# First layer norm by pairs, x before the down weights, half of the score masks through ScalarE and GpSimd, and the end in pieces

## What was changed

1. Layer norm 1 is done by pairs of tiles; its reciprocal square root starts from ScalarE's Sqrt and VectorE's reciprocal, followed by one Newton step, where it was a bit trick and three Newton steps. All four tiles are normalised on VectorE. The first gate and up products run by pairs of tiles. ScalarE loads the Sqrt table first and the Silu table later. The first third of the up weights is converted on GpSimd, and the masks are built behind the layer norm.
2. The second half of x is loaded ahead of the down weights.
3. The upper half of the scores is copied from PSUM by ScalarE and multiplied with the mask in SBUF by GpSimd.
4. The last h, its rounding and its down product are done in two halves, and the last two tiles are added and stored one by one.
5. The lists of all engines have a new order, PSUM banks are assigned anew, and 26 and 2 products of zeros are run instead of 34 and 6.

```diff
-WARM = (34, 6)
+WARM = (26, 2)
...
+            load_x(1)
             sp.dma_start(wd[:, :, :].bitcast(I32), w_down.rearrange("(k p) n -> p k n", p=P)).then_inc(w_down_loaded, 16)
-            load_x(1)
...
-                    for i in range(2):
+                    for i in range(2 - h):
...
+                for t in (2, 3):
+                    sp.wait_ge(res_done, b * N_DN + (6 + t))
+                    sp.dma_start(out_t[1, :, t], xr[:, 1, t]).then_inc(x_stored[1], 16)
...
+            def mask_high(b, n):
+                pool.wait_ge(high_copied, b * N_CH + (n + 1))
+                own = half_scores(n, 2)
+                nc.gpsimd.tensor_tensor(own, own, causal[:, :].unsqueeze(1).unsqueeze(1).broadcast_to([P, 2, 4, P]),
+                                        ALU.mult).then_inc(high_masked, 1)
...
+            def root_of(b, i):
+                pair = slice(2 * i, 2 * i + 2)
+                act.wait_ge(first_var, 2 * b + i + 1)
+                nc.scalar.activation(root[:, pair], var_eps[:, pair], ACT.Sqrt).then_inc(first_root, 1)
...
+            def hi_of_last_h(split, b, i):
+                if split:
+                    tok = slice(i * PAIR, i * PAIR + PAIR)
+                    act.wait_ge(h_done, b * N_H + (N_GU + i + 2))
+                    nc.scalar.activation(hT16[:, 1, KF - 1, 0, tok], h32[:, 1, tok], ACT.Copy).then_inc(h_hi_done, 1)
...
+            def copy_high(b, n):
+                act.wait_ge(s_done, b * N_CH + (n + 1))
+                if n > 1:
+                    act.wait_ge(pv_done, b * N_CH + (n - 1))
+                nc.scalar.activation(half_scores(n, 2), pair_of_banks(SC_BANK[n], 2), ACT.Copy).then_inc(high_copied, 1)
...
                 elu_parts(split, b, 0, 0)
                 elu_parts(split, b, 0, 1)
                 even_q(b, 0, 0)
+                elu_parts(split, b, 0, 2)
+                even_q(b, 0, 1)
+                elu_parts(split, b, 0, 3)
                 copy_xt(split, b, 4, 0)
-                elu_parts(split, b, 0, 2)
                 copy_xt(split, b, 4, 1)
-                elu_parts(split, b, 0, 3)
-                even_q(b, 0, 1)
...
-            def mask_high(b, n):
-                dve.wait_ge(s_done, b * N_CH + (n + 1))
-                if n > 1:
-                    dve.wait_ge(pv_done, b * N_CH + (n - 1))
-                nc.vector.tensor_tensor(half_scores(n, 2), pair_of_banks(SC_BANK[n], 2),
-                                        causal[:, :].unsqueeze(1).unsqueeze(1).broadcast_to([P, 2, 4, P]),
-                                        ALU.mult).then_inc(high_masked, 1)
...
-                ln_stats(b, 1)
-                newton_rstd(b, 1)
-                ln_apply(b, 1, 0)
+                first_ln_stats(b)
+                first_ln_apply(b)
+                second_ln_apply(b)
+                lo_of_xt(split, b, 1, 0)
                 if split:
-                    up16(1)
-                lo_of_xt(split, b, 1, 0)
+                    masks()
                 lo_of_xt(split, b, 1, 1)
...
                 transpose_xn(b, 1, 0)
+                keep_clock(4, WARM[1])
+                first_gate(split, b, 0)
                 transpose_xn(b, 1, 1)
-                keep_clock(4, WARM[1])
-                gate(split, b, 0)
-                up(split, b, 0)
+                first_up(split, b, 0)
+                first_gate(split, b, 1)
+                first_up(split, b, 1)
...
-                pe.wait_ge(high_masked, b * N_CH + 1)
+                pe.wait_ge(high_copied, b * N_CH + 1)
                 score(b, 1)
```

More of the change, by code:

```diff
@@ L38 @@
 NL = len(LIMITS)
[L41 to L55, removed]
+XT_BANK = ((0, 2), (6, 7), (7, 3), (0, 5), (6, 5), (5, 7))
+GATE_BANK = (1, 4, 6, 0, 1, 0, 1, 0, 7, 1, 5, 1, 0, 3, 5, 0, 6, 0, 6, 5, 1, 6, 1, 3)
+UP_BANK = (3, 5, 7, 2, 3, 2, 3, 6, 2, 3, 6, 2, 2, 6, 7, 1, 4, 1, 4, 0, 7, 4, 2, 6)
+DOWN_BANK = ((4, 5), (0, 4), (2, 3), (0, 5))
+QK_BANK = ((5, 6, 1, 3), (7, 6, 2, 6))
+V_BANK = ((7, 2), (7, 2))
+KT_BANK = ((4, 6), (3, 7))
+RT_BANK = ((2, 0), (6, 5))
+OUT_BANK = ((4, 7), (7, 4))
+ST_BANK = (2, 0)
+DEN_BANK = (6, 1)
+SC_BANK = ((0, 1, 3, 4), (0, 1, 3, 4), (0, 1, 3, 4), (0, 1, 3, 4), (2, 3, 5, 6), (2, 3, 4, 5), (1, 2, 3, 4), (0,
     1, 2, 3))
-NUM_BANK = (5, 6, 5, 6, 7, 6, 4, 0)
-CHECK_BANK = 5
-WARM = (34, 6)
+NUM_BANK = (5, 7, 5, 1, 0, 7, 4, 1)
+CHECK_BANK = 7
+WARM = (26, 2)
 NS = 2 * KF
 N_LN = 6
-N_XN = 2 * N_LN - 1
+N_XN = 2 * N_LN
+N_LATER = N_LN - 1
 N_GU = 2 * NS
-N_DN = 8
+N_H = N_GU + 1
+N_DN = 9
 N_CH = 2 * T
@@ L140, in build @@
         rstd = sb("rstd", [P, T])
-        guess = sb("guess", [P, 2, T])
+        guess = sb("guess", [P, T])
         square = sb("square", [P, T])
         product_v = sb("product_v", [P, T])
-        shift = sb("shift", [P, T])
+        root = sb("root", [P, T])
         silu = sb("silu", [P, 2, HALF])
@@ L669, in lo_of_w, with sums_of_stats @@
                                                op0=ALU.mult, op1=ALU.subtract).then_inc(split_ready, 1)
+            def sums_of_stats(own_t):
+                mean_e, dev_e, mean_o, dev_o = (stats[:, own_t, i] for i in (1, 2, 4, 5))
+                nc.vector.tensor_tensor(mean2[:, own_t], mean_e, mean_o, ALU.add)
+                nc.vector.tensor_tensor(gap[:, own_t], mean_e, mean_o, ALU.subtract)
+                return nc.vector.scalar_tensor_tensor(out=dev[:, own_t], in0=dev_e, scalar=E * LN_EPS, in1=dev_o,
+                                                      op0=ALU.add, op1=ALU.add)
@@ new lines, in means, with variances @@
+            def means(own_t):
+                nc.vector.tensor_scalar(mean[:, own_t], mean2[:, own_t], 0.5, None, ALU.mult)
+                return nc.vector.scalar_tensor_tensor(out=gap2[:, own_t], in0=gap[:, own_t],
+                                                      scalar=0.25 / (XN_UP * XN_UP), in1=gap[:, own_t],
+                                                      op0=ALU.mult, op1=ALU.mult)
+            def variances(own_t):
+                return nc.vector.scalar_tensor_tensor(out=var_eps[:, own_t], in0=dev[:, own_t],
+                                                      scalar=1.0 / (E * XN_UP * XN_UP), in1=gap2[:, own_t],
+                                                      op0=ALU.mult, op1=ALU.add)
@@ new lines, in squares, with products, rstds @@
+            def squares(own_t):
+                return nc.vector.scalar_tensor_tensor(out=square[:, own_t], in0=guess[:, own_t], scalar=-0.5,
+                                                      in1=guess[:, own_t], op0=ALU.mult, op1=ALU.mult)
+            def products(own_t):
+                return nc.vector.tensor_tensor(product_v[:, own_t], square[:, own_t], var_eps[:, own_t], ALU.mult)
+            def rstds(own_t):
+                return nc.vector.scalar_tensor_tensor(out=rstd[:, own_t], in0=product_v[:, own_t], scalar=1.5,
+                                                      in1=guess[:, own_t], op0=ALU.add, op1=ALU.mult)
@@ L677, in ln_stats @@
                 for t in range(T):
-                    if at < 3 and t % 2 == 0:
+                    if at == 2 and t % 2 == 0:
                         dve.wait_ge(x_loaded[h][t // 2], 16 * (b + 1))
@@ L681, in ln_stats @@
                 last.then_inc(stats_done, 1)
-                up = XN_UP
-                own(stats_done, b * N_LN + at)
-                mean_e, dev_e, mean_o, dev_o = (stats[:, :, i] for i in (1, 2, 4, 5))
-                nc.vector.tensor_tensor(mean2[:, :], mean_e, mean_o, ALU.add)
-                nc.vector.tensor_tensor(gap[:, :], mean_e, mean_o, ALU.subtract)
-                nc.vector.scalar_tensor_tensor(out=dev[:, :], in0=dev_e, scalar=E * LN_EPS, in1=dev_o,
-                                               op0=ALU.add, op1=ALU.add).then_inc(sums_done, 1)
@@ L698, in newton_rstd @@
-            def newton_rstd(b, at):
-                step = 9 * (b * N_NEWTON + at - 1)
-                def done(instruction):
-                    nonlocal step
-                    instruction.then_inc(newton_steps, 1)
-                    step += 1
-                    dve.wait_ge(newton_steps, step)
-                own(var_ready, b * N_LN + at)
-                done(nc.vector.tensor_scalar(guess[:, 0].bitcast(I32), var_eps[:, :].bitcast(I32), -0.5, RSQRT_MAGIC,
-                                             ALU.mult, ALU.add))
-                for i in range(3):
-                    now = guess[:, i % 2]
-                    done(nc.vector.scalar_tensor_tensor(out=square[:, :], in0=now, scalar=-0.5, in1=now,
-                                                        op0=ALU.mult, op1=ALU.mult))
-                    done(nc.vector.tensor_tensor(product_v[:, :], square[:, :], var_eps[:, :], ALU.mult))
-                    last = nc.vector.scalar_tensor_tensor(out=rstd[:, :] if i == 2 else guess[:, (i + 1) % 2],
-                                                          in0=product_v[:, :], scalar=1.5, in1=now,
-                                                          op0=ALU.add, op1=ALU.mult)
```

(162 more changed lines are left out.)

485 lines of the change are left out of this document (248 added, 237 removed).

## What the kernel has to compute

```python
x = x + 0.5 * ffn(layernorm(x))       # ffn: (silu(y wg^T) * (y wu^T)) wd^T, hidden 768, int32 weights / 127
x = x + attn(layernorm(x))            # 16 heads of 16
x = x + 0.5 * ffn(layernorm(x))
# attn: q', k' = elu(q) + 1, elu(k) + 1
#       out = q' . cumsum(k' v^T) / (q' . cumsum(k') + 1e-6), then @ out_w + out_b
```

## Baseline

| what | value |
|---|---|
| time, median of 3 runs (lowest to highest) | 149.64 us (148.78 to 150.12) |
| the profiled execution's own time | 149.19 us |
| its span | 147.1 us on the slowest core |
| TensorE (PE) busy | 133.0 us, 90% |
| VectorE (DVE) busy | 116.4 us, 79% |
| ScalarE (ACT) busy | 70.2 us, 48% |
| GpSimd (POOL) busy | 56.6 us, 38% |
| granted TensorE clock by core | 0.97 to 0.99 |

### Profiler output for the unedited kernel

How to read it: one execution, slowest core, us unless ns; L and a number is a source line. 1 busy time by engine, 2 the same in 40 slices (tenths; PEclk the granted TensorE clock), 3 DMA queues, 4 the chain that set the end, 5 groups by cost and what they waited for, 6 DMA issues and landing times.

```text
span 147.1 us, 3310 instructions; the slowest of 8 cores (144.0 to 147.2 us)
## 1 busy us (share of the span) xinstructions
PE 133.0 (90%) x1290; PEld 84.8 (58%) x1290; DVE 116.4 (79%) x240; ACT 70.2 (48%) x120; POOL 56.6 (38%) x77
## 2 busy tenths in 40 slices
PE   6999996999999994899989999889999999999820
PEld 2345454764667662458567778667654666556510
DVE  7965899859965989979598986997859968996540
ACT  4165546834576469735991423113245463354300
POOL 2006964403984058650251192223144660353000
PEclk9999999999999999779999999999999999999995
DMA  4989870000000000000000000000000000130022
GB/s 139 202 251 277 160 260 1 0 0 0 0 4 2 0 0 2 4 0 0 0 4 0 7 4 0 4 0 4 4 0 0 0 0 0 53 94 0 0 76 82
DMA packets 4819, 6.02 MB, mean 41 GB/s; under 512 B 448, under 2 KB 3776, under 8 KB 4800
## 3 DMA queue, kind: packets, MB, share of 16 engines
q1 hardware_dynamic: 4800, 5.77, 14.6%
HBM read 4.72 MB, written 1.05 MB: 39 GB/s over the span
## 4 chain that ended last, share of the span: by engine, by line
PE 72%; DVE 7%; DMA 7%; SPq 6%; issue 3%; ACT 1%; DVEq 0%
PE ps L1092 25%; PE ps L1156 14%; PE ps L1135 11%; DMA bo<-b_out 7%; PE ps L1242 6%; PE ps L1266 5%; PE ps L1113 3%; PE ps L1260 3%; PE ps L1204 2%; SPq L290 2%; DVE xn L735 2%; DVE scores L814 2%; PE ps L1194 1%; DVE scores L806 1%; PE ps L1215 1%
## 5 line engine op out<-in xcount | busy, mean ns | idle before, releaser
L367 POOL TENSOR_TENSOR hT<-h,hT 128x512 f16<-128x512 f32 x19 | 22.1, 1166 | 23.1 <-ACT hT L480 22.5
L1156 PE MATMUL ps<-wd,hT 128*128 128x256 f16 x192 | 24.7, 273 | 1.3 <-DVE hT L764 1.2
L1135 PE MATMUL ps<-xT,wg 128*128 128x512 f16 x96 | 24.7, 379 | 0.0
L1092 PE MATMUL ps<-xT,wu 128*128 128x512 f16 x96 | 24.6, 379 | 0.0
L1156 PEld LDWEIGHTS ps<-wd,hT 128*128 128x128 f16 x192 | 18.6, 98 | 8.1 <-DVE hT L764 1.7
L755 DVE SCALAR_TENSOR_TENSOR h<-ps,silu 128x512 f32<-128x512 f32 x24 | 16.3, 686 | 8.8 <-PE ps L1092 5.9
L480 ACT ACTIVATE hT<-h 128x512 f16<-128x512 f32 x24 | 15.1, 628 | 16.1 <-DVE h L755 16.1
L473 ACT ACTIVATE silu<-ps 128x512 f32<-128x512 f32 x24 | 14.3, 595 | 14.0 <-PE ps L1135 13.9
L1092 PEld LDWEIGHTS ps<-xT,wu 128*128 128x128 f16 x96 | 9.4, 98 | 8.9
L1092 PE MATMUL ps<-xT,wqkv 128*128 128x512 f16 x48 | 12.1, 390 | 2.6 <-DVE xT L744 2.6
L735 DVE TENSOR_SCALAR xn<-xr,mean,rstd 128x256 f32<-128x256 f32 x22 | 14.0, 687 | 0.5 <-POOL rstd L340 0.5
(11 more groups left out here) (105 smaller groups left out, 212.1 us busy)
## 6 DMA issues: line engine op xcount, KB each, us to landing
xr<-x SPq DMA_DIRECT2D x4, 256.0 KB, 6.8
out<-xr SPq DMA_DIRECT2D x4, 256.0 KB, 3.4
wg<-w_gate SPq DMA_DIRECT2D x3, 256.0 KB, 7.3
wu<-w_up SPq DMA_DIRECT2D x3, 256.0 KB, 7.5
wd<-w_down SPq DMA_DIRECT2D x1, 768.0 KB, 10.9
wqkv<-w_qkv SPq DMA_DIRECT2D x1, 768.0 KB, 11.4
wo<-w_out SPq DMA_DIRECT2D x1, 256.0 KB, 11.4
bv<-b_v SPq DMA_DIRECT2D x1, 128.0 KB, 10.0
```

The costliest lines, as they stand in the source:

```text
L367: nc.gpsimd.tensor_tensor(hT16[:, s // KF, s % KF, 1, :], h32[:, n % 2, :], hT16[:, s // KF, s % KF, 0, :], ALU.subtract).then_inc(h_lo_do ...
L1092: last = nc.tensor.matmul(dst, stationary, moving, start=(i == 0), stop=(i == len(terms) - 1))
L1135: last = nc.tensor.matmul(ps[:, GATE_BANK[n], :], stationary, moving, start=(i == 0), stop=(i == len(terms) - 1))
L1156: last = nc.tensor.matmul(dst, part, (wd16 if split else wd)[:, k, :], start=(k == 0 and r == 0 and t % 2 == 0), stop=(k == KF - 1), skip_ ...
```

## Forecast, written ahead of the run

The prediction took TensorE to bound most of the kernel, so that its idle time and the two ends count. It summed 149.6 - 1.3 - 2.3 - 0.6 + 0.6 - 0.6 = 145.4 us, range 142.8 to 148.6 us.

## Timing with the edit

New time over old: 1.032, so slower.

| kernel | time, median (lowest to highest) | ratio to before, 95% interval |
|---|---|---|
| before, same chip | 149.88 us (148.78 to 151.53) | 1 |
| changed | 153.94 us (153.28 to 154.50) | 1.032 (1.028 to 1.036) |

The change makes the kernel slower by about 4.1 us.

A forecast was written before the change was run, and what follows sets the result against it.

The forecast's parts named there:

- The start: At the start: masks built behind the first layer norm and a square root with one Newton step by pairs; 1.3 us less.
- The second half of x ahead of the down weights: TensorE's 2.3 us wait for the normalised second half goes once x loads ahead of the down weights; 2.3 us less.
- The wait of 2.6 us for xT stays: TensorE's wait for xT: unchanged, as ScalarE still has all first-half elu parts and xT copies now stand behind them.
- The masks: In attention: VectorE loses 9.7 us of masks, 0.6 us less; ScalarE copies and GpSimd masks not hidden, 0.6 us more.
- The tail in halves: At the tail: the last h, its rounding and the last store overlap in halves; 0.6 us less.
- The rival: In attention: longer scores-to-values way shows in all eight chunks, 8.8 us, about 153.6 us; slower by over 1%: chance 0.08.

## Review

### Why the prediction was wrong

The prediction was 145.4 us, with 142.8 to 148.6 us as its range; the kernel took 153.94 us. The loss has one main cause, which the prediction had put at nothing. But even with that cause taken away the kernel took 149.9 us and not 145.4, so the gains that were forecast failed to come as well.

**The main cause.** VectorE can stand still while GpSimd works on SBUF, and the new order put one such pair right where TensorE waits. GpSimd's addition of the output bias to the second half of x (2.35 us) begins 0.2 us before VectorE's last step on the transposed keys (kT) of the first half. kT then takes 2.69 us instead of 0.68 us, TensorE waits 2.4 us, and its granted clock is 1.2 instead of 2.4 GHz for 3.4 to 6.8 us from within this wait on. (The kernel before also lost the clock here, for 3.4 us on seven of eight cores, with a wait of 2.6 us for xT, the transposed tokens.) With nothing changed but this addition put behind kT, the kernel took 150.9 us instead of 153.9 us. With GpSimd's clears of the value tile v_tok moved away from VectorE's conversions of the up weights as well, it took 149.9 us beside 150.4 us of the kernel before (ratio 0.995, 0.990 to 1.001). With these two collisions gone the loss against before is gone. Of the two, the clears alone gave 0.9 us, which is within the noise (1.021 to 1.034, against 1.028 to 1.036 of the changed kernel).

The Trainium skill, page "SBUF — State Buffer", section "Who interferes with whom", states that a VectorE instruction with two SBUF inputs contends with a GpSimd instruction that reads SBUF, and that copies, casts and tensor-scalar steps in a two-port mode contend with any; "the other fully blocks (not throttle)". This case's traces agree: kT has two SBUF inputs and took 2.69 us; the conversions took 3.16 us beside clears that only write, and 0.75 us without them; VectorE's masks, with one input in PSUM, took about 1.2 us in all kernels.

Step by step:

- *The start, 1.3 us less through a shorter first layer norm.* Missed. The first normalised tile comes 1.55 us earlier on the slowest core (7.26 instead of 8.81 us), but the products of the second slice start no earlier: at 14.0 to 15.0 us on the eight cores, where it was 13.9 to 15.5 us. By pairs of tiles, TensorE waits four times for xT, 1.7 us in all, with half as much work between the waits. The step priced the way to the first tile and not the way to the second pair.
- *The second half of x ahead of the down weights, 2.3 us less.* The size was wrong, and no gain is shown: this alone, made in the kernel before, gave 0.3% (interval from 1.0% less to 0.3% more). The wait did become shorter on most cores. The 2.3 us were read on the one core where the wait is longest; on two other cores it was 0.3 us. With x ahead 0.2 to 1.4 us of it stayed, and two cores waited 0.6 us for the down weights instead. In the changed kernel TensorE waited 1.0 us for this layer norm on every core, with or without the conversions that took 3.16 us beside the clears.
- *The wait of 2.6 us for xT stays, as ScalarE holds it.* This is the step that failed. It counted nothing for what GpSimd does to VectorE there. ScalarE does hold this stage until 59.9 us after the start, but the forecast let VectorE follow at once. TensorE's idle time there grew to 3.4 us in three pieces (0.4, 0.6 and 2.4 us), of which 2.0 us are the collision, and the lower clock stretched the work after it: transposes of k 1.94 instead of 1.06 us, scores 2.09 instead of 1.15 us. With the addition moved the idle times there were 0.4, 0.6 and 0.4 us, so without the collision this wait would not have stayed either, but shrunk. A sign of the collision stood in the kernel before, where kT took 1.17 us beside the same addition.
- *The masks, 0.6 us less on VectorE and 0.6 us more for what isn't hidden.* The durations were close: 2.49 us for a mask on GpSimd (2.3 forecast), 1.02 us for a copy on ScalarE (1.2 forecast). In the new order the new way is mostly hidden, as the step says: with all masks back on VectorE the changed kernel was no faster (155.2 us), and with the new way in place and the two collisions gone it was level with the kernel before. In the old order, with places chosen by hand, the new way cost 7.4 us, and there TensorE waited at the end of GpSimd's masks. What the step left out is what 20 us more of GpSimd do to VectorE: the fifth layer norm's first two tiles took 2.89 us beside a mask, and TensorE waited 1.6 us for them. No run moved that mask, so what it costs in time isn't known.
- *The tail in halves, 0.6 us less.* Nearly right up to the last addition, missed at the end of the kernel: from the end of the last up product to the end of the last residual it is 3.67 us (143.97 to 147.64) instead of 4.18 us (138.29 to 142.47). To the end of the span only 0.15 us remain (8.73 against 8.88 us).
- *The rival, 153.6 us through 8.8 us of longer way from scores to values.* That its number is close to the measured one is luck. Taking the longer way out of the changed kernel made it no faster, and leaving it in while two other steps of GpSimd moved gave back the whole loss. It did come true in the old order, where the new way alone led to 157.1 us.

Where the forecast gains went is seen with both steps moved. TensorE waits there 1.7 us for xT at the start, 1.0 us for the second layer norm, 2.6 us for the fourth and fifth, and 2.0 us in four small pieces, 7.3 us together. In the kernel before it was 4.7 to 6.6 us, 2.6 us of it in one wait (the wait at the tail is in neither sum). The full clock in the middle, and a first gate product about 1.6 us earlier, are set against that; which of these weighs how much was not separated.

### What to carry to other kernels

Before a step moves to GpSimd, or GpSimd's list is put in a new order, look at what VectorE runs at those times: in these traces VectorE steps with two SBUF inputs (kT, the scan), and casts and tensor-scalar steps from SBUF to SBUF, were held until GpSimd's instruction ended, while steps with an input in PSUM kept their 0.68, 0.74 and 1.2 us. Read it from the spread of durations within one group (0.68 to 2.69 us here), since the page counts the standing still as busy. Long steps of GpSimd that nobody waits for soon, such as clears and bias additions, belong behind a semaphore that holds them off VectorE's critical steps, and a wait should be read on all cores before its removal is priced.

### What was not expected of the hardware

- A short idle time can cost more than itself: 2.0 us of blocked VectorE cost 3.1 us of kernel time, as the granted clock was 0.50 for 6.8 us of the slowest core. Without the 2.0 us the clock stayed at 1.00 in this stage, although TensorE still had idle times of 0.4, 0.6, 0.4 and 0.5 us there.
- The same wait doesn't always cost the clock. In the kernel before, TensorE waited 2.6 us for xT on all eight cores. On seven the clock was 0.50 for 3.4 us, from late in the wait on; on the eighth it stayed at 1.00, and from the first q, k, v product to the first score it took 15.5 instead of 16.9 to 17.1 us.
- It is the one that starts second that is held. In the changed kernel VectorE's scan began at 80.81 us and took its 1.27 us, while GpSimd's mask, begun at 80.88 us, took 3.35 instead of 2.35 us.
- Very small VectorE steps are held as well: a step on 128x4 elements of the second layer norm's statistics (line 720 of the changed kernel) took 1.13 us beside GpSimd's rounding of h, and 0.16 us otherwise.
- The cores differ in the first stage: the same program waited 1.3 us for the converted down weights on two of eight cores and not at all on the others (on five of eight with only the bias addition moved, on none with the clears moved), and the slowest core sets the time.
